# Moving the first pass of attention earlier within the second pass of the unit before

## The chip, the cores and the metric

The kernel runs on one core of one Trainium2 chip. The metric is the device time of one execution in microseconds, the median of several runs. The core's engines are TensorE (PE in the profile, its weight loads PEld), VectorE (DVE), ScalarE (ACT), GpSimd (POOL) and SyncE (SP, which issues most transfers).

## The reference, cut to what matters

A tower of four transformer layers over 4 sequences of 512 tokens and one class token (513), width 256, 16 heads of width 16. The layers differ in their attention: the tokenizer's own plain softmax attention over the 512 tokens and a linear attention (layer 0), softmax attention with rotary embedding and an ALiBi bias (layer 1), a segmented one (layer 2), softmax attention with shared key heads (layer 3). Each is followed by a mixture of experts or a feed-forward block. The change touches the three full softmax attentions, which all compute

```python
logits = jnp.einsum('bhqd,bhkd->bhqk', q, k) / math.sqrt(HEAD_DIM)   # layer 1: + min(j - i, 0) * slope * 8
attn = jax.nn.softmax(logits, axis=-1)
vals = jnp.einsum('bhqk,bhkd->bhqd', attn, v)
```

## The kernel before, in words

`stage_attn` runs three times. The first call has 512 keys (the class token is a query only, k0 = 1) and no bias; the second has 513 keys and the bias (`alibi`); the third has 513 keys and no bias. These are called the first, second and third stage here. Each works through 16 units; a unit is four heads of one sequence. Queries and keys are stored as three bf16 parts, six products of parts stacked in 96 rows.

The softmax needs each query's maximum before the exponentials. So a unit has two passes:

- **First pass** ("p1", L819 and L813): for every head and block of 128 queries TensorE multiplies queries with keys into one of two PSUM slots (`slot`), and VectorE reduces the slot to the maximum of each query (L951 without bias, L947 with bias, L934 and L929 for the last query). There are 18 such items in the first stage (512 keys at once) and 34 in the others (two halves of the keys each). A slot is used again when VectorE has reduced it (`next_slot` waits for `slot_used`).
- **Maxima** ("mm", L956 to L964, on VectorE): the maxima are negated and split into two bf16 parts. Then "mt": TensorE transposes them into the two slots (L833, L830), VectorE copies the first (L704, called by the code of "mt"), and ScalarE the second (L1051, written behind all of the step's exponentials). They become eight more rows (96 to 103) of the unit's queries.
- **Second pass** ("s2", L878, L875): for every tile of 128 keys and one head TensorE computes the transposed scores with the maxima already subtracted, into one of two PSUM tiles; in the second stage VectorE adds the bias (L1014); ScalarE takes the exponential (L1046). There are 16 tiles in the first stage, 17 in the others, the last one holding the single last key of all four heads. After four tiles TensorE multiplies with the values ("av", L795) in two halves, at the second and third tile of the next four; the last four tiles' halves come at the head of the next step ("av_last").
- **Output**: ScalarE copies the sums (OU, L1033), TensorE transposes them into the slots and VectorE normalises ("o1", L985 and L988); a second transpose and copy bring them into place ("o2", L1001).

The steps are software-pipelined: step u carries the second pass of unit u, the first pass of unit u + 1 and the output of unit u - 1. `plan` writes out by hand in which order their items stand, and TensorE and VectorE both follow that order; ScalarE and GpSimd follow only their own parts. `P0` and `P1` in `plan` say between which tiles of the second pass the items of the first pass are spread evenly: the k-th item is put out as soon as k (P1 - P0) < NI (s - P0), where s is the tile counted in halves. "mm" stands ahead of tile P1 and "mt" ahead of tile P1 + 1; "o1" stands behind tile 1, and "o2" behind tile 4 (second stage) or 7. The step before unit 0 has the first pass alone, the step of the last unit has no first pass.

Queues and waits around it: the loads of queries and keys are issued on SP four units ahead in buffers, each when the second pass of the unit four before has ended; the first item of a first pass waits for its load. GpSimd makes the bias tables of unit u + 1 (L1087, L1089) head by head in step u. "mt" on TensorE waits for the maxima (`m_ready`). The first tile of the next unit waits until all slots of the step before are used, ScalarE's copy of the maxima included.

Of the kernel before, what the change touches and what calls it, by code (L numbers as in the profile page):

```python
# [78 lines left out]
def build(nc, a, out):  # L79
    ctx = ExitStack()  # L80
    with ctx:
# [477 lines left out]
        def stage_attn(k0, alibi):  # L559
# [14 lines left out]
            N2 = (NC - over) * GH + over  # L574
# [93 lines left out]
                step(NU - 1, 1, NU // 2 - 1, NW - 1, NU // NW - 1, slots_before(NU - 1, False), False, True, True)  # L668
                step(NU, 0, NU // 2, 0, NU // NW, slots_before(NU, False), False, False, True)

            P0, P1 = 3 if alibi else 4, N2 - 2

            def plan(do1, do2, do3):
                out, n1 = [], 0
# [2030 lines left out]

        stage_qkv(0, False)
        stage_attn(1, False)
        stage_project(1024, 512, True, none)
        stage_load(prefetch_attn(1, "lin"))
# [7 lines left out]
        stage_norm()  # L2717
        stage_qkv(2, True)
        stage_attn(0, True)
        stage_project(1024, 512, False, none)  # L2720
        stage_load(prefetch_attn(3, "seg"))
# [10 lines left out]
        stage_norm()  # L2732
        stage_qkv(4, False)
        stage_attn(0, False)
        stage_project(1024, 512, False, none)
        stage_ternary(3, NL3)
# [158 lines left out]
```

## Time and profile before

| what | value |
|---|---|
| median of 3 runs | 3538.08 us (3534.01 to 3542.62) |
| profiled execution, its own time | 3544.37 us |
| its span, first to last instruction | 3542.6 us |
| mean granted TensorE clock | 0.814 |
| first stage, units 1 to 15 (159.23 to 452.44) | 293.21 us, clock 0.99 |
| second stage, units 1 to 15 (1218.61 to 1727.65) | 509.04 us, clock 0.65 |
| third stage, units 1 to 15 (2950.20 to 3324.93) | 374.73 us, clock 0.89 |

The three stretches are measured from the first copy of sums to the last, 15 units apart. The busy times of an engine say how much work it has in a stretch, not which wait ends last. A granted clock of 1.00 is 2.4 GHz and 0.50 is 1.2 GHz; values between are means over a stretch. In a row of the timeline the bracket holds the engine's idle time before the row and what ended it.

### The profile page before, as it was taken

The page shows a single profiled execution, that of the slowest core. Times are in us where ns is not written, and L with a number is a line of the kernel's source. Part 1 is how long each engine was busy: PE and PEld are TensorE (multiplying, and loading weights), DVE is VectorE, ACT ScalarE, POOL GpSimd, SP SyncE. Part 2 cuts the span into 40 slices and gives each one's busy share as a digit, 9 for nine tenths or more (in the row PEclk, how much of TensorE's full clock was granted, in tenths as well). Part 3 has the DMA queues.
Part 4 walks back from the last instruction along what each step waited for, and adds up shares of the span by engine and source line. Part 5 has one row for each costly group of instructions (what it writes and reads, how often), then busy time and mean ns, then how long its engine had stood idle before and what let it go on. Part 6 is the DMA issues. An engine that isn't in the chain of part 4 may idle for free. (4 is left out here: it accounts for less than half of the span.)

```text
span 3542.6 us, 49669 instructions
## 1 busy us (share of the span) xinstructions
PE 2584.5 (73%) x13164; PEld 1451.7 (41%) x13165; DVE 1874.3 (53%) x5111; ACT 1047.7 (30%) x1909; POOL 543.4 (15%) x495
## 2 busy tenths in 40 slices
PE   6688868667266678787799995744596458888697
PEld 3233345544143233333366664424364223333354
DVE  3577745512244676777455554895122446666543
ACT  3355532211012233333322111112132234444343
POOL 0000000230400433334100000232401200000111
PEclk9799978788668565657699997875698678788899
DMA  6322130122234211110000002000211351111000
GB/s 213 84 54 54 30 123 16 39 85 74 66 120 101 49 30 31 34 27 19 24 1 1 0 1 95 0 0 20 75 59 50 85 130 36 37 38 37 4 0 24
DMA packets 137650, 174.15 MB, mean 49 GB/s; under 512 B 20103, under 2 KB 120119, under 8 KB 136471
## 3 DMA queue, kind: packets, MB, share of 16 engines
q1 hardware_dynamic: 111702, 143.94, 14.6%
q0 software_dynamic: 13824, 16.93, 1.8%
q10 hardware_dynamic: 11968, 11.54, 1.0%
q8 instruction: 58, 0.95, 0.1%
q14 instruction: 98, 0.80, 0.1%
HBM read 108.21 MB, written 64.05 MB: 49 GB/s over the span
## 5 line engine op out<-in xcount | busy, mean ns | idle before, releaser
L1046 ACT ACTIVATE stage_E<-stage_S 128x513 f32<-128x513 f32 x800 | 470.3, 600 | 684.1 <-DVE stage_S L1014 330.1
L819 PE MATMUL stage_slot<-stage_KS,stage_QS 96*128 96x256 bf16 (+2 forms) x1280 | 439.9, 360 | 230.0 <-DMA stage_KS<-k_parts 72.2
L951 DVE TENSOR_REDUCE stage_mx<-stage_slot 128x1 f32<-128x512 f32 (+2 forms) x768 | 361.9, 510 | 119.3 <-PE stage_slot L819 110.8
L819 PEld LDWEIGHTS stage_slot<-stage_KS,stage_QS 96*128 96x128 bf16 x1280 | 128.3, 104 | 575.5 <-DVE stage_mx L947 219.4
L878 PE MATMUL stage_S<-stage_QS,stage_KS 104*128 104x257 bf16 (+1 forms) x1536 | 343.1, 318 | 17.3 <-ACT stage_E L1046 13.3
L795 PE MATMUL stage_AV<-stage_E,stage_VG 128*32 128x257 f32 (+1 forms) x3072 | 300.3, 482 | 14.8 <-ACT stage_E L1046 13.6
L947 DVE CUSTOM_DVE_ANT_0 stage_scr<-stage_slot,stage_G 128x257 f32<-128x257 f32 (+1 forms) x512 | 205.9, 423 | 113.3 <-PE stage_slot L819 82.7
L2215 PE MATMUL stage_gu<-stage_xT,FW 128*128 128x342 f32 x816 | 252.8, 453 | 0.0
L878 PEld LDWEIGHTS stage_S<-stage_QS,stage_KS 104*128 104x128 bf16 x1536 | 141.8, 108 | 126.5 <-ACT stage_E L1046 55.3
L296 PE MATMUL stage_tr<-ident,stage_ln_xn 114*128 114x114 f32 x144 | 33.0, 406 | 207.5 <-DVE stage_ln_xn L221 207.5
L2215 PEld LDWEIGHTS stage_gu<-stage_xT,FW 128*128 128x128 f32 x816 | 154.4, 191 | 67.3 <-issue 1.4
L1089 POOL TENSOR_SCALAR stage_G<-ATW,stage_SL 128x969 f32<-128x969 f32 x64 | 173.5, 2711 | 13.3 <-POOL stage_G L1089 9.3
L1014 DVE SCALAR_TENSOR_TENSOR stage_S<-ATW,stage_SL,stage_S 128x513 f32<-128x513 f32 (+3 forms) x256 | 139.9, 553 | 42.8 <-PE stage_S L878 39.4
L2232 PE MATMUL stage_py<-FW,stage_h 128*114 128x256 f32 x612 | 149.6, 380 | 11.5 <-DVE stage_ya L2383 11.0
L2042 PE MATMUL stage_bk<-FW,stage_hT 128*128 x416 | 112.5, 408 | 56.0 <-issue 38.9
L2395 DVE TENSOR_TENSOR stage_h<-stage_sg,stage_gu 128x342 f32<-128x342 f32 x102 | 52.1, 511 | 174.5 <-ACT stage_sg L2284 174.4
L357 POOL TENSOR_TENSOR H<-H,stage_tmp 114x256 f32 x72 | 52.3, 726 | 593.5 <-DVE stage_tmp L346 589.8
L2085 POOL DMA_INDIRECT stage_XN<-y_slots,stage_pos x72 | 82.7, 1149 | 391.1 <-DMA y_slots<-stage_ys 369.8
L2015 PE MATMUL stage_bk<-FW,stage_xT 128*128 x352 | 138.3, 544 | 5.1 <-issue 4.1
L2284 ACT ACTIVATE stage_sg<-stage_gu 128x342 f32<-128x342 f32 x102 | 46.6, 457 | 296.1 <-PE stage_gu L2215 296.0
L435 PE MATMUL stage_pq<-XT,ATW 128*128 x384 | 100.3, 412 | 40.2 <-ACTq L462 29.4
L427 PE MATMUL stage_pv<-ATW,stage_xb 128*114 128x512 f32 (+1 forms) x240 | 114.4, 606 | 19.8 <-DVE stage_vs L497 19.8
(292 smaller groups left out, 3980.4 us busy)
## 6 DMA issues: line engine op xcount, KB each, us to landing
stage_VG<-v_rows SPq DMA_DIRECT2D x48, 256.0 KB
stage_xs<-x_slots SPq DMA_DIRECT2D x44, 256.0 KB, 2.8
y_slots<-stage_ys ACTq DMA_DIRECT2D x44, 256.0 KB, 2.2
v_rows<-stage_vs SPq DMA_DIRECT2D x48, 228.0 KB
x_slots<-stage_zero SPq DMA_DIRECT2D x1, 10240.0 KB, 33.3
q_parts<-stage_part SPq DMA_DIRECT2D x36, 256.5 KB, 4.1
k_parts<-stage_part SPq DMA_DIRECT2D x36, 256.5 KB, 5.2
stage_QS<-q_parts SPq DMA_DIRECT2D x48, 192.4 KB
```

The lines of the kernel that those rows point to most:

```text
L427: m = e.matmul(pv[n % 2][0:qn, :], xb[:, kb, q0:q0 + qn], ATW[:, kb, 512:1024], start=kb == 0, stop=kb == KB - 1)
L795: m = e.matmul(AV[VW * j:VW * j + VW, W0 + h0:W0 + h0 + hw], VG[r][0:cn, c, VW * j:VW * j + VW], E[(r * NC + c) % 2 * GH + j][0:cn, h0:h0 ...
L819: e.matmul(ps[0:qn, 0:hw], QS[w1][0:R0, j, q0:q0 + qn], KS[w1][0:R0, j, h0:h0 + hw], start=True, stop=True).then_inc(slot_ready, 1)
L878: m = e.matmul(tile[0:cn, W0 + h0:W0 + h0 + hw], KS[w][0:R1, j, c0:c0 + cn], QS[w][0:R1, j, h0:h0 + hw], start=True, stop=True)
L947: e.tensor_tensor_reduce(scr[n % 2][0:qn, 0:hw], ps[0:qn, 0:hw], G1[0:qn, j, C0 - q0 + h0:C0 - q0 + h0 + hw], 1.0, -BIG, ALU.add, ALU.max, ...
L951: e.tensor_reduce(mx[0:qn, i, j, h:h + 1], ps[0:qn, 0:hw], AX.X, ALU.max)\
L1014: e.scalar_tensor_tensor(out=v, in0=D2[0:cn, C0:C0 + T - c0], scalar=SL[r][0:cn, j:j + 1], in1=v, op0=ALU.mult, op1=ALU.add).then_inc(sa_r ...
L1046: e.activation(E[(r * NC + c) % 2 * GH + j][0:cn, :], S2[(r * N2 + s) % 2][0:cn, W0:W0 + T], ACT.Exp, scale=HD ** -0.5).then_inc(e_ready, 1)
L1089: e.tensor_scalar(G1[:, j, :], D1[:, :], SL[r1][:, j:j + 1], None, ALU.mult)\
L2015: m = e.matmul(o, xT[r][:, kb, g, :], FW1[:, kb, bass.ds(col, GW)], start=kb == 0, stop=kb == KB - 1)
L2215: m = e.matmul(gu[slot][g][:, 0:CW], FW1[:, kb, w0:w0 + P], xT[r][:, kb, :], start=kb == 0, stop=kb == KB - 1)
L2232: m = e.matmul(y, hb[(r * NX + x) % 2][b][:, TP * j:TP * j + TP], FW2[:, x * NHB + b, :], start=b == 0, stop=b == NHB - 1)
```

## The change

One line sets where the first pass of the next unit lies within the second pass:

```diff
-            P0, P1 = 3 if alibi else 4, N2 - 2
+            P0, P1 = 2, N2 - 6
```

`N2` is the number of second-pass tiles, 16 in the first stage and 17 in the others. The items of the first pass, spread over tiles 4 to 13 (first stage), 3 to 14 (second) and 4 to 14 (third), are now spread over tiles 2 to 9, 2 to 10 and 2 to 10. "mm" moves from tile 14 to 10 in the first stage and from 15 to 11 in the others, and "mt" from 15 to 11 and from 16 to 12. All other items keep their place relative to the tiles.

## Rows read from the trace of the kernel before

**Rows 1.** The page, part 1: busy time, share of the span, instructions.
```profile
PE 2584.5 (73%) x13164; PEld 1451.7 (41%) x13165; DVE 1874.3 (53%) x5111; ACT 1047.7 (30%) x1909; POOL 543.4 (15%) x495
```

**Rows 2.** By windows: stretch, length, busy of PE, PEld, DVE, ACT, POOL, clock, DMA, GB/s.
```profile
179.09:198.93 19.84, 16.46 (x137) 6.91 (x138) 14.74 (x30) 10.77 (x19) 0.00 (x0) 1.00 0.23 54
439.67:452.44 12.77, 10.91 (x106) 4.41 (x104) 1.73 (x6) 9.54 (x18) 0.00 (x0) 1.00 0.01 3
...
1427.03:1461.35 34.32, 26.63 (x166) 10.38 (x164) 24.82 (x97) 11.82 (x20) 12.76 (x8) 0.70 0.14 31
1704.29:1727.65 23.36, 18.64 (x118) 6.23 (x116) 10.09 (x22) 10.46 (x18) 0.00 (x0) 0.63 0.00 1
...
3107.09:3131.34 24.25, 19.67 (x165) 8.80 (x164) 17.25 (x47) 11.50 (x19) 0.00 (x0) 1.00 0.20 44
3156.78:3185.57 28.79, 25.48 (x166) 10.54 (x165) 17.41 (x47) 11.49 (x19) 0.00 (x0) 0.70 0.17 37
3311.11:3324.93 13.82, 12.25 (x118) 5.24 (x116) 1.73 (x6) 10.03 (x18) 0.00 (x0) 1.00 0.01 1
```

**Rows 3.** Timeline of a first-stage unit: start, duration, engine, line, count, idle before.
```profile
181.27 0.39 PE L819 MATMUL stage_slot<-stage_KS,stage_QS 96*128 96x512 bf16 x1 [0.16 <-DVE stage_ON L988]
...
181.78 2.48 DVE L951 TENSOR_REDUCE stage_mx<-stage_slot 128x1 f32<-128x512 f32 x4 [0.23 <-PE stage_slot L819]
...
194.68 0.20 DVE L956 TENSOR_REDUCE stage_M<-stage_mx 128x20 f32<-128x40 f32 x1
...
197.05 0.60 ACT L1046 ACTIVATE stage_E<-stage_S 128x513 f32<-128x513 f32 x1 [1.01 <-PE stage_S L878]
197.68 1.02 ACT L1051 ACTIVATE stage_QS<-stage_slot 8x1028 bf16<-8x1028 f32 x1
...
197.80 1.08 PE L795 MATMUL stage_AV<-stage_E,stage_VG 128*32 128x257 f32 x16 [0.78 <-ACT stage_E L1046]
```

**Rows 4.** Groups by form, VectorE, same unit: count, busy, mean ns, idle before.
```profile
L951 DVE TENSOR_REDUCE stage_mx<-stage_slot 128x1 f32<-128x512 f32 x16 | 10.1, 685 | 1.1 <-PE stage_slot L819 1.0
```

**Rows 5.** Timeline of ScalarE, the first stage's step without a first pass.
```profile
447.67 1.69 ACT L1046 ACTIVATE stage_E<-stage_S 128x513 f32<-128x513 f32 x3 [0.30 <-PE stage_S L878]
...
450.56 0.60 ACT L1046 ACTIVATE stage_E<-stage_S 128x513 f32<-128x513 f32 x1 [0.30 <-PE stage_S L878]
```

**Rows 6.** Timeline of a third-stage unit (VectorE, ScalarE).
```profile
3109.78 2.84 DVE L951 TENSOR_REDUCE stage_mx<-stage_slot 128x1 f32<-128x257 f32 x7 [0.22 <-PE stage_slot L819]
3112.98 1.23 DVE L951 TENSOR_REDUCE stage_mx<-stage_slot 128x1 f32<-128x256 f32 x3 [0.36 <-PE stage_slot L819]
...
3127.03 0.20 DVE L956 TENSOR_REDUCE stage_M<-stage_mx 128x20 f32<-128x40 f32 x1
...
3129.34 0.60 ACT L1046 ACTIVATE stage_E<-stage_S 128x513 f32<-128x513 f32 x1 [1.41 <-PE stage_S L875]
```

**Rows 7.** Timeline of ScalarE, the third stage's step without a first pass.
```profile
3319.12 1.69 ACT L1046 ACTIVATE stage_E<-stage_S 128x513 f32<-128x513 f32 x3 [0.30 <-PE stage_S L878]
...
3322.01 1.09 ACT L1046 ACTIVATE stage_E<-stage_S 128x513 f32<-128x513 f32 x2 [0.30 <-PE stage_S L878]
```

**Rows 8.** Groups by form, VectorE, a second-stage unit.
```profile
L947 DVE CUSTOM_DVE_ANT_0 stage_scr<-stage_slot,stage_G 128x257 f32<-128x257 f32 x16 | 6.8, 425 | 3.3 <-PE stage_slot L819 3.0 <-DVE stage_mx L947 0.2
L947 DVE CUSTOM_DVE_ANT_0 stage_scr<-stage_slot,stage_G 128x256 f32<-128x256 f32 x16 | 6.7, 421 | 2.6 <-PE stage_slot L819 2.5
...
L1014 DVE SCALAR_TENSOR_TENSOR stage_S<-ATW,stage_SL,stage_S 128x129 f32<-128x129 f32 x4 | 1.4, 353 | 0.0
```

**Rows 9.** Timeline of a second-stage unit (VectorE, ScalarE).
```profile
1457.04 0.20 DVE L956 TENSOR_REDUCE stage_M<-stage_mx 128x20 f32<-128x40 f32 x1
...
1458.99 1.22 DVE L704 CAST stage_QS<-stage_slot 8x1024 bf16<-8x1024 f32 x1
...
1459.34 0.60 ACT L1046 ACTIVATE stage_E<-stage_S 128x513 f32<-128x513 f32 x1 [0.40 <-PE stage_S L875]
```

**Rows 10.** Timeline of ScalarE, the second stage's step without a first pass.
```profile
1720.14 0.60 ACT L1046 ACTIVATE stage_E<-stage_S 128x513 f32<-128x513 f32 x1 [0.61 <-DVE stage_S L1014]
...
1723.25 1.09 ACT L1046 ACTIVATE stage_E<-stage_S 128x513 f32<-128x513 f32 x2 [0.96 <-DVE stage_S L1014]
```

## The prediction

> **What bounds the kernel now.** Part 1 of the page first: no engine is near full [rows 1], so the time is lost in waits, and a wait is read in its own stage. The change touches only attention, which runs three times: plain with 512 keys (the first), with the ALiBi bias (the second), plain with 513 keys (the third). I then read the view by windows, one unit a window [rows 2]: a unit takes 19.84, 34.32 and 24.25 us. The last unit of each stage has no first pass of a following unit to carry and takes 12.77, 23.36 and 13.82 us. That step is the key to everything below: it shows what the tiles of the second pass cost when no first pass lies between them.
>
> Then the timeline of one unit. I count from the moment ScalarE copies the last unit's sums (OU); T is when the reduction of the maxima ("mm", L956) starts. In the first stage the unit starts at 179.09. Its first product of the first pass starts at 181.27 on TensorE, and the row says why not sooner: it waited for VectorE's normalisation of the unit before ("o1", stage_ON L988), which holds both slots [rows 3]. VectorE's first reduction follows at 181.78, four of them in 2.48 us, 0.62 each with nothing between. Over the whole unit the 16 wide reductions are 10.1 us of busy time with only 1.1 us of idle before them [rows 4]. So from 181.78 to T = 194.68 (15.59 after the start) VectorE is the bound, and the second pass's tiles ride along for nothing: they wait for TensorE, which waits for slots. The last exp starts at 197.05, T + 2.37, and the next unit opens at 198.93.
>
> The third stage is built alike: T = 3127.03 - 3107.09 = 19.94, the last exp at T + 2.31 [rows 6]. VectorE idles 0.36 us at a time there, where TensorE is in a half of the value product (AV). In the second stage VectorE also adds the bias to every tile: T = 1457.04 - 1427.03 = 30.01, the last exp at T + 2.30 [rows 9], and the 32 reductions have 3.3 + 2.6 = 5.9 us of idle before them [rows 8], since TensorE runs at a granted clock of 0.70 [rows 2].
>
> **The change part by part.** (a) The 18 or 34 first-pass items lie on tiles 2 to 9 instead of 4 to 13 (first stage), 2 to 10 instead of 4 to 14 (third) or 3 to 14 (second). Nothing is added or removed. (b) mm and the transposes and copies of the maxima ("mt") come four tiles sooner, at tiles 10/11 of 16 or 11/12 of 17. (c) The steps before unit 0 and of the last unit keep their order, so 15 steps of each stage change.
>
> *The earlier start is worth nothing.* The first item already waits for o1's slots, not for its place in the order, and o1 hangs on OU, which stays. TensorE now has items queued ahead of tiles 2 and 3, so the exps of those tiles come about a microsecond later; ScalarE has slack there (10.77 of 19.84 us busy). In the second stage VectorE only swaps the bias of tile 2 with two reductions.
>
> *The tail is longer.* After mt four more tiles now stand without first-pass work to hide behind. First stage: mm, two AV halves and mt fall in the same pattern, so the exp of tile 11 starts at T + 2.37, and from tile 11 to tile 15 the step without a first pass takes 450.56 - 447.67 = 2.89 us [rows 5] (same AV halves, same clock 1.00). Third stage: from tile 12, the middle one of the three at 3319.12, to tile 16, the second of the two at 3322.01, again 2.9 [rows 7]. Second stage: mt's copy on VectorE (L704, 1.22 us, ending at T + 3.17) now stands ahead of the bias of tile 12; before, only the tile without bias came behind it. Exp 12 then starts at about T + 3.6 (0.35 for the bias), exp 13 0.6 later at T + 4.2, and from 13 to 16 the step without a first pass takes 1723.25 + 0.5 - 1720.14 = 3.6 [rows 10]: last exp at T + 7.8 instead of T + 2.3, so 5.5.
>
> *T comes sooner, but less.* What shortens the first pass is only what VectorE no longer waits for. First stage: 1.1 us of idle, part of it at the head and behind the output transposes; fewer AV halves and tiles lie between, so I take 0.4 of at most 0.7, nearest to the row's own idle. Unit: 2.9 - 0.4 = **+2.5** (2.2 to 2.9). Third stage: AV halves between first-pass items go from five to three; two gaps of 0.36 make 0.7 (0 to 1.8, all five). Unit: 2.9 - 0.7 = **+2.2** (1.1 to 2.9). Second stage: four bias additions leave the phase, 0.35 each by the row of their smallest form, 1.4; the idle of 5.9 shrinks by the share of tiles (9 of 12, 1.5) or of AV halves (3 of 5, 2.4), I take 2.0. T falls by 3.4. Unit: 5.5 - 3.4 = **+2.1** (all idle gone: 5.5 - 1.4 - 5.9 = -1.8; none: +4.1).
>
> *What is moved and costs nothing.* PE's wait for the maxima (mt) holds the next tile behind it for one exp gap, as before, only four tiles sooner. The AV halves at tiles 9 and 10 cover mm as those at 13 and 14 did. SP's loads are issued at the start of a step for the unit after next; no first-pass item waits for one in the middle of a stage. POOL's bias tables start after the last exp of the unit before and fill 12.76 of 34.32 us [rows 2]; they are asked for sooner by one or two reductions and run ahead of them. ScalarE's half of mt (L1051, 1.02 us at 197.68) is written behind all exps and is not moved, so the step from one unit to the next is not shortened. Were it gone, the last AV halves still run from 197.80 for 1.08 us [rows 3], after the last exp, and hold tile 0 to the same moment.
>
> *The sum.* 14 full steps a stage and half a price for unit 0, which has no o1 and so can use the early start: 14.5 x (2.5 + 2.2 + 2.1) = 14.5 x 6.8 = 99 us. The profiled execution took 3544.37 (span 3542.6), 6 over the median of 3538.08; on it the sum is 3643, on the median **3637 us**, +2.8%.
>
> **The rivals.**
> A. *A first-pass item costs the same wherever it lies, or the gaps fill completely.* For: unit less step without first pass is 7.1 us for 18 items (0.39 each, against 0.62 on VectorE) and 10.4 for 34 (0.31), so items look cheaper than VectorE's time. At best the gaps give 14.5 x (2.2 + 1.1 - 1.8) = 22 us (3560); if the tail hid too, 0 (3538). Against: the cheapness is the tiles riding along, and the reductions are back to back already.
>
> B. *TensorE's clock stays up.* The second stage's unit runs at a mean granted clock of 0.70, a mix of 1.2 and 2.4 GHz; in the third stage a unit at 0.70 takes 28.79 us against 24.25 at 1.00 [rows 2]. If the tail, where the products of the second pass follow each other more closely, held 2.4 GHz in the second stage too, a unit there would gain between 4.5 (that pair) and 10.1 (34.32 - 24.25, the bias wholly hidden); with the middle, 7.3, and some 20 us for the slow units of the third stage, 14.5 x 7.3 + 20 = 126: 3637 - 126 = 3511. It decides from a second-stage unit under 34.32 - 4.7 = 29.6 us on, as the other two stages cost 68 together. Against: the second stage's step without a first pass has 0.63, lower than the unit with one. The Trainium skill (TensorE: Matmul & The Clock Gate, "What's actually happening") says that the throttled clock is the default and activity releases it; by that rule the tail, where TensorE has no slots to wait for, would hold the clock, and the row of 0.63 speaks against it.
>
> C. *The clock falls in more units.* The packed phase has fewer AV halves, so TensorE waits more on VectorE. If nine more units of the third stage take the slow form, 9 x 4.5 = 41 us: 3678. For: the fall shows in the first-pass phase. Against: the phase is shorter.
>
> **How the numbers follow.** Forecast 0.71, A 0.10 (half of it within 0.2%, half at 3545 to 3575), B 0.05, C 0.14. The bounds summed: 22 us at the lower end, 14.5 x (2.9 + 2.9 + 4.1) = 144 at the upper, 3560 to 3682; with C's share on top I take 3572 to 3692. Faster by over 0.2% (7 us, about what a measurement of this kernel can tell from no change): 0.05; within: 0.05; slower: 0.90.
>
> **What would show it.** Units of about 22.3, 36.4 and 26.4 us. T at 15.2, 26.6 and 19.2 after OU. The first reduction still about 2.7 after OU. After L704 four exps with nothing on VectorE but the bias; in the second stage a gap of over a microsecond ahead of exp 12. The last unit of each stage unchanged. It is wrong if T falls by as much as the tail grows (2.9 in the plain stages, 5.5 with the bias), or if the first reduction comes earlier than 2 us after OU, or if the granted clock of the second stage leaves 0.65 to 0.70.

## The result and the profile after

The changed kernel takes 3721.51 us (median of 4 runs, 3714.74 to 3724.60) against 3536.05 for the kernel before: a ratio of 1.0521, 95% interval 1.0497 to 1.0545. The direction was forecast, the size not: 3637 was predicted, and the time lies above the range. The profiled execution took 3714.74 us, 170.4 more than that of before; the medians differ by 185.5. What follows accounts for the 170.4.

Part 1 of the page after: TensorE has as many instructions as before [rows 1] and 139 us more of busy time; VectorE, ScalarE and GpSimd have no more than before. So its products became slower.

```profile
PE 2723.9 (73%) x13164; PEld 1467.3 (40%) x13165; DVE 1868.3 (50%) x5111; ACT 1043.2 (28%) x1909; POOL 543.2 (15%) x495
```

The view by windows of the changed kernel (columns as in [rows 2]), the three stages first, each from its first copy of sums to its last; then a unit at full clock and one below it in the first stage, a unit of the second and of the third, and the last unit of the second:

```profile
161.02:509.57 348.55, 283.45 (x2010) 106.04 (x2010) 209.66 (x426) 161.87 (x269) 0.00 (x0) 0.87 0.17 38
1273.11:1815.72 542.61, 423.50 (x2414) 155.33 (x2412) 352.74 (x1380) 172.63 (x284) 176.46 (x96) 0.64 0.11 25
3038.14:3495.45 457.31, 401.22 (x2414) 154.06 (x2412) 243.00 (x664) 169.42 (x285) 0.00 (x0) 0.68 0.13 29
...
161.02:183.49 22.47, 17.26 (x137) 7.00 (x138) 14.55 (x30) 10.97 (x19) 0.00 (x0) 1.00 0.21 48
183.49:207.52 24.03, 19.59 (x137) 7.41 (x138) 14.92 (x30) 10.88 (x18) 0.00 (x0) 0.86 0.21 45
1310.65:1348.29 37.64, 29.17 (x166) 10.71 (x165) 24.45 (x97) 11.58 (x20) 12.79 (x8) 0.64 0.14 29
3068.74:3102.40 33.66, 30.02 (x166) 11.29 (x165) 17.02 (x47) 11.44 (x19) 0.00 (x0) 0.59 0.14 32
1795.71:1815.72 20.01, 14.98 (x118) 5.46 (x116) 10.05 (x22) 10.46 (x18) 0.00 (x0) 0.83 0.00 1
```

The stages took 293.21, 509.04 and 374.73 us before. They are 55.3, 33.6 and 82.6 longer, 171.5 together: to one us the whole difference, so it lies in attention. In the two plain stages the granted clock fell, from 0.99 to 0.87 and from 0.89 to 0.68.

The next table is worked out from the starts of L1033 and L956 in the two traces: means over the 14 units of each stage that carry a next unit's first pass. T is counted from OU as in the prediction; the tail is the rest of the unit.

| stage | T before | T after | moved by (forecast) | tail before | tail after | moved by (forecast) |
|---|---|---|---|---|---|---|
| first | 15.79 | 16.67 | +0.88 (-0.4) | 4.25 | 7.31 | +3.06 (+2.9) |
| second | 29.90 | 27.79 | -2.11 (-3.4) | 4.79 | 9.53 | +4.74 (+5.5) |
| third | 20.94 | 22.19 | +1.25 (-0.7) | 4.84 | 9.48 | +4.64 (+2.9) |

14 x (3.94 + 2.63 + 5.89) = 174.4, less 3.35 for the second stage's last unit (23.36 before, now 20.01), gives the 171 of the stages. Forecast was 14 x 6.8 = 95. Of the 79 between them T makes 14 x (1.28 + 1.29 + 1.95) = 63 and the tail 16: 2 in the first stage, -11 in the second, 24 in the third.

Timeline of the changed kernel, first stage (columns as in [rows 3]): first T of the unit 161.02:183.49, then the unit 183.49:207.52.

```profile
176.35 0.20 DVE L956 TENSOR_REDUCE stage_M<-stage_mx 128x20 f32<-128x40 f32 x1
...
185.67 0.72 PE L819 MATMUL stage_slot<-stage_KS,stage_QS 96*128 96x512 bf16 x2 [0.70 <-DVE stage_ON L988]
...
186.17 2.69 DVE L951 TENSOR_REDUCE stage_mx<-stage_slot 128x1 f32<-128x512 f32 x4 [0.23 <-PE stage_slot L819]
...
187.52 0.61 PE L819 MATMUL stage_slot<-stage_KS,stage_QS 96*128 96x512 bf16 x1 [0.21 <-DVE stage_mx L951]
...
200.38 0.20 DVE L956 TENSOR_REDUCE stage_M<-stage_mx 128x20 f32<-128x40 f32 x1
...
202.75 1.69 ACT L1046 ACTIVATE stage_E<-stage_S 128x513 f32<-128x513 f32 x3 [1.41 <-PE stage_S L878]
...
205.64 0.60 ACT L1046 ACTIVATE stage_E<-stage_S 128x513 f32<-128x513 f32 x1 [0.30 <-PE stage_S L878]
...
206.26 1.02 ACT L1051 ACTIVATE stage_QS<-stage_slot 8x1028 bf16<-8x1028 f32 x1
```

Three steps of the prediction can be read off. The first product of the first pass still waits for VectorE's normalisation (L988), and the first reduction comes 186.17 - 183.49 = 2.68 after OU, as before (181.78 - 179.09 = 2.69). The tail is the forecast one: the exp of tile 11 at T + 2.37, then 205.64 - 202.75 = 2.89 to tile 15. And the step to the next unit is the old one: from L1051 to OU 207.52 - 206.26 = 1.26, before 198.93 - 197.68 = 1.25 [rows 3]. What differs is T: 176.35 - 161.02 = 15.33 in the unit at clock 1.00, where 15.2 was forecast, and 200.38 - 183.49 = 16.89 in the unit at 0.86. The product of 187.52 takes 0.61 us, one of the same kind took 0.39 before.

By windows of 2 us, the place where the clock falls in these two kinds of unit (first stage, then third):

```profile
185.49:187.49 2.00, 1.33 (x5) 0.47 (x5) 1.73 (x6) 0.60 (x1) 0.00 (x0) 0.97 0.53 132
187.49:189.49 2.00, 1.97 (x6) 0.82 (x7) 1.73 (x3) 0.60 (x1) 0.00 (x0) 0.50 0.72 121
...
3072.74:3074.74 2.00, 1.67 (x8) 0.67 (x9) 1.85 (x6) 0.60 (x1) 0.00 (x0) 1.00 0.13 47
3074.74:3076.74 2.00, 1.81 (x8) 0.79 (x9) 1.68 (x5) 0.60 (x1) 0.00 (x0) 0.58 0.82 133
```

It falls early in the first pass: 3.7 to 5.0 us after OU in ten of the first stage's 14 units (three lose it near 14 us, the first one never), and 6.2 to 6.7 us after OU in eleven of the third's (3.4 in the other three). Ahead of the fall shown, TensorE was never idle for longer than the 0.70 us of the row of 185.67, and busy for 1.36 and 1.33 of the first two stretches of 2 us. The unit of 161.02, with 1.33 and 1.34 there, kept its clock, so that share does not tell the two apart. Behind the fall TensorE is busy nearly all the time, with slower products, and VectorE waits for it. The groups by form say how long (VectorE, changed kernel; first stage at 1.00 and at 0.86, third stage at 0.59):

```profile
L951 DVE TENSOR_REDUCE stage_mx<-stage_slot 128x1 f32<-128x512 f32 x16 | 9.9, 683 | 1.0 <-PE stage_slot L819 1.0
...
L951 DVE TENSOR_REDUCE stage_mx<-stage_slot 128x1 f32<-128x512 f32 x16 | 10.3, 686 | 2.2 <-PE stage_slot L819 2.0
...
L951 DVE TENSOR_REDUCE stage_mx<-stage_slot 128x1 f32<-128x257 f32 x16 | 6.7, 422 | 1.8 <-PE stage_slot L819 1.6
L951 DVE TENSOR_REDUCE stage_mx<-stage_slot 128x1 f32<-128x256 f32 x16 | 6.7, 419 | 3.0 <-PE stage_slot L819 3.0
```

At full clock the idle is that of before (1.1 [rows 4]); below it, 2.2. In the third stage it is 4.8; the kernel before has 2.8 there at full clock (unit 3107.09:3131.34):

```profile
L951 DVE TENSOR_REDUCE stage_mx<-stage_slot 128x1 f32<-128x257 f32 x16 | 6.8, 424 | 1.3 <-PE stage_slot L819 1.0
L951 DVE TENSOR_REDUCE stage_mx<-stage_slot 128x1 f32<-128x256 f32 x16 | 6.7, 421 | 1.5 <-PE stage_slot L819 1.3
```

In the third-stage unit of the changed kernel the clock does not come back before the unit ends, so the tail suffers too. Four of the stage's 14 units are like that; in the other ten the clock comes back 3.7 to 4.0 us before the end, and the tail takes 8.7 to 8.9 us. Timeline, third stage, unit 3068.74:3102.40:

```profile
3091.16 0.20 DVE L956 TENSOR_REDUCE stage_M<-stage_mx 128x20 f32<-128x40 f32 x1
...
3097.68 1.17 ACT L1046 ACTIVATE stage_E<-stage_S 128x513 f32<-128x513 f32 x2 [0.96 <-PE stage_S L878]
```

T is 3091.16 - 3068.74 = 22.42, and 3102.40 - 3091.16 = 11.24 follow; 7.2 would have at full clock (2.9 + 4.3, the 3131.34 - 3127.03 of [rows 2, 6]).

The second stage, unit 1310.65:1348.29, timeline and groups by form:

```profile
1338.68 0.20 DVE L956 TENSOR_REDUCE stage_M<-stage_mx 128x20 f32<-128x40 f32 x1
1340.74 1.22 DVE L704 CAST stage_QS<-stage_slot 8x1024 bf16<-8x1024 f32 x1
1342.26 1.09 ACT L1046 ACTIVATE stage_E<-stage_S 128x513 f32<-128x513 f32 x2 [1.54 <-DVE stage_S L1014]
1345.37 1.09 ACT L1046 ACTIVATE stage_E<-stage_S 128x513 f32<-128x513 f32 x2 [0.74 <-DVE stage_S L1014]
```
```profile
L947 DVE CUSTOM_DVE_ANT_0 stage_scr<-stage_slot,stage_G 128x257 f32<-128x257 f32 x16 | 6.8, 424 | 3.1 <-PE stage_slot L819 3.1
L947 DVE CUSTOM_DVE_ANT_0 stage_scr<-stage_slot,stage_G 128x256 f32<-128x256 f32 x16 | 6.7, 420 | 2.3 <-PE stage_slot L819 2.3
```

The gap ahead of exp 12 is there (1.54 us), that exp starts at T + 3.58 (forecast 3.6), and the last one, 0.55 into the pair at 1345.37, at T + 7.2 (forecast 7.8). But the idle before the 32 reductions only fell from 5.9 [rows 8] to 5.4, where I had taken 2.0 off it; with the four bias additions (1.4) that makes 1.9 of the measured 2.11. The clock of this unit is back at 1.00 only 33.8 us after OU, 5.8 us behind T.

### The profile page after: what moved, and what is told of

Its sections match the earlier page's. It is cut to its first block and busy times, and to the rows that moved or that the text cites. A ratio compares the mean times of both kernels' runs of the same rounds, so it can differ in the third digit from the quotient of the medians.

```text
span 3712.9 us, 49669 instructions
## 1 busy us (share of the span) xinstructions
PE 2723.9 (73%) x13164; PEld 1467.3 (40%) x13165; DVE 1868.3 (50%) x5111; ACT 1043.2 (28%) x1909; POOL 543.2 (15%) x495
## 5 line engine op out<-in xcount | busy, mean ns | idle before, releaser
L819 PE MATMUL stage_slot<-stage_KS,stage_QS 96*128 96x256 bf16 (+2 forms) x1280 | 471.7, 395 | 233.6 <-DMA stage_KS<-k_parts 71.0
L878 PE MATMUL stage_S<-stage_QS,stage_KS 104*128 104x257 bf16 (+1 forms) x1536 | 373.3, 346 | 20.8 <-ACT stage_E L1046 16.7
L795 PE MATMUL stage_AV<-stage_E,stage_VG 128*32 128x257 f32 (+1 forms) x3072 | 325.3, 518 | 30.9 <-ACT stage_E L1046 30.9
L795 PEld LDWEIGHTS stage_AV<-stage_E,stage_VG 128*32 128x32 f32 x3072 | 83.5, 128 | 121.3 <-issue 114.7
L985 DVE RECIPROCAL stage_rec<-stage_slot 114x16 f32<-114x16 f32 x96 | 20.2, 211 | 219.2 <-PE stage_slot L840 218.7
L427 PE MATMUL stage_pv<-ATW,stage_xb 128*114 128x512 f32 (+1 forms) x240 | 114.9, 607 | 20.5 <-DVE stage_vs L497 20.3
```

Of the source, the lines that this page charges most:

```text
L427: m = e.matmul(pv[n % 2][0:qn, :], xb[:, kb, q0:q0 + qn], ATW[:, kb, 512:1024], start=kb == 0, stop=kb == KB - 1)
L795: m = e.matmul(AV[VW * j:VW * j + VW, W0 + h0:W0 + h0 + hw], VG[r][0:cn, c, VW * j:VW * j + VW], E[(r * NC + c) % 2 * GH + j][0:cn, h0:h0 ...
L819: e.matmul(ps[0:qn, 0:hw], QS[w1][0:R0, j, q0:q0 + qn], KS[w1][0:R0, j, h0:h0 + hw], start=True, stop=True).then_inc(slot_ready, 1)
L878: m = e.matmul(tile[0:cn, W0 + h0:W0 + h0 + hw], KS[w][0:R1, j, c0:c0 + cn], QS[w][0:R1, j, h0:h0 + hw], start=True, stop=True)
```

## The experiments

Twelve kernels, each compared with runs of the kernel before on the same chip. Stage lengths are those of the table in the profile section, 293.2, 509.0 and 374.7 us before, with the clock in brackets; each is that of one profiled execution. The same text does not always give the same length: the first stage of e9, unchanged, took 298.3, and the third stages of e9 and e12, with the same edit, took 363.8 and 370.2. So 5 or 6 us in one stage tell nothing by themselves.

**The two halves of the change, one at a time.**

```diff
-            P0, P1 = 3 if alibi else 4, N2 - 2
+            P0, P1 = 2, N2 - 2
```

> Half of the change: the first pass begins at tile 2 (P0 = 2) but ends where it ended before (P1 = N2 - 2), so there is no longer tail. From the first copy of sums to the last the stages took 293, 509 and 375 us before and 349, 543 and 457 after. Theory 'head' (items ahead of tiles 2 and 3 push the first halves of the value product back, TensorE thins out at the head of the unit and its clock falls there): the clock of the plain stages falls as after the change (0.87 and 0.68) and they take about 305 and 415 us, the second about 505. Theory 'packing' (the clock falls because the items stand closer together): items are thinner here than before, the clock stays at 0.99 and 0.89, stages 293, 509, 375 within 5 us.

3576.9 us, 1.0135 (1.0087 to 1.0184). Stages 294.5 (1.00), 510.8 (0.64), 415.9 (0.75). By windows, first and third stage:

```profile
160.22:454.74 294.52, 240.12 (x2010) 100.75 (x2010) 207.96 (x426) 161.81 (x269) 0.00 (x0) 1.00 0.20 45
...
2933.67:3349.52 415.85, 359.21 (x2414) 150.61 (x2412) 246.23 (x664) 172.21 (x284) 0.00 (x0) 0.75 0.14 32
```

With the first stage's clock at 1.00 the earlier start gains nothing; T is 15.90 there instead of 15.6, so it costs 0.3. The 41 us of the third stage come with the clock: one of its units held it and took 24.22, as before (24.25 [rows 2]), the others 25.8 to 31.5.

```diff
-            P0, P1 = 3 if alibi else 4, N2 - 2
+            P0, P1 = 3 if alibi else 4, N2 - 6
```

> The other half: the first pass begins where it began before (tile 4, with bias 3) and ends six tiles short (P1 = N2 - 6), so the items stand closer than in either kernel and the tail is there. Theory 'head': the clock is that of before, only the tail is paid, stages about 329, 575 and 410 us. Theory 'packing': the clock falls at least as far as after the change, the plain stages take 349 and 457 us or more.

3683.4 us, 1.0415 (1.0361 to 1.0469). Stages 347.4 (0.89), 545.8 (0.62), 429.7 (0.75). The first stage's units alternate between 23.4 us with T = 15.42 and 24.4 with T = 16.8; in the third, 27.5 with T = 20.2 and up to 33.5 with T = 22.2. So the early end alone brings the long tail of all three stages, and it brings the clock down in the first stage, which the early start alone doesn't. The third stage's clock falls by either half: that stage is 41 and 55 us longer, and 83 by both. The 41 hold no longer tail; the 55 and the 83 hold one, forecast at 14 x 2.9 = 41.

**Filling TensorE.** Products of the second pass are issued more than once, onto the same tile, with the same result; nothing else is changed. First on the changed kernel, for every tile ahead of the maxima:

```diff
+            fill = 4 if alibi else 2
...
-                                    m = e.matmul(tile[0:cn, W0 + h0:W0 + h0 + hw], KS[w][0:R1, j, c0:c0 + cn],
+                                    for _ in range(fill if do1 and s < P1 else 1):
+                                        m = e.matmul(tile[0:cn, W0 + h0:W0 + h0 + hw], KS[w][0:R1, j, c0:c0 + cn],
```

> The changed kernel with TensorE kept busier: in steps with a first pass each second-pass product ahead of mm is issued twice over the same tile (four times in the stage with the bias), which leaves the values as they are. Theory 'clock' (the time beyond the forecast is the fallen clock): granted clock back at about 1.00 in the plain stages, units 22.4 and 26.4 us as forecast for a full clock, stages about 326 and 383 us; the second stage gains too, under 500 us; total near 3560. Rival 'order' (VectorE and TensorE wait on each other in the packed phase at any clock): the extra products only add work, stages at 349 and 457 us or longer, total over 3715.

3781.7 us, 1.0686 (1.0642 to 1.0730): the total is of no use, since four products a tile make the second stage 103 us longer than in the changed kernel, where under 500 us had been expected of it. So in the stage with the bias the fill shows nothing of the clock's price. The plain stages do. By windows: first stage, third stage, one third-stage unit; and that unit's T on VectorE's timeline (the edit shifts the line).

```profile
160.29:494.00 333.71, 274.76 (x2290) 128.80 (x2290) 208.41 (x426) 163.12 (x269) 0.00 (x0) 0.99 0.17 40
3133.93:3565.29 431.36, 366.45 (x2722) 174.23 (x2720) 240.68 (x664) 169.43 (x284) 0.00 (x0) 0.86 0.14 32
3314.50:3341.24 26.74, 22.22 (x188) 11.24 (x187) 17.12 (x47) 11.38 (x20) 0.00 (x0) 1.00 0.18 41
```
```profile
3333.93 0.19 DVE L959 TENSOR_REDUCE stage_M<-stage_mx 128x20 f32<-128x40 f32 x1
```

More work on TensorE made the first stage 15 us and the third 26 shorter than in the changed kernel; the third misses the expected 383, since nine of its 14 units still lose the clock. Most of the first stage's units take 22.8 to 22.9 us (forecast 22.3), the third-stage unit at full clock 26.74 with T = 3333.93 - 3314.50 = 19.43 (forecast 26.4 and 19.2). Where the clock is held, a unit is within about 0.6 us of the forecast; the third-stage units that still lose it take 29.5 to 32.4, and two more, of 34.0 and 35.1, hold a stall of 3 to 4 us besides (last section).

The same fill on the kernel before, where more tiles (14 to 15 instead of 10 to 11) stand ahead of the maxima:

```diff
+            fill = 4 if alibi else 2
...
+                                    for _ in range(fill if do1 and s < P1 else 1):
```

> The kernel before with the same extra products ahead of mm (twice, with bias four times). Theory 'clock': the slow units of the third stage go, about 350 us instead of 375, the first stage stays at 293, the second runs at a clock well over 0.65 and loses 50 us or more: total 3420 to 3490. Rival 'order': the clock is no limit of the units and the extra products cost up to 0.2 us a tile, 16 tiles, 45 steps: 3538 to 3680.

3576.7 us, 1.0106 (1.0065 to 1.0147). Stages 305.7 (1.00), 527.9 (0.94), 384.3 (0.96). By windows, a second-stage unit:

```profile
1268.92:1303.16 34.24, 27.98 (x256) 17.85 (x255) 25.52 (x97) 11.80 (x19) 12.79 (x8) 1.00 0.14 33
```

It takes 34.24 us at clock 1.00, 34.32 at 0.70 before. The time expected by theory 'clock' (3420 to 3490 us, second stage 50 us shorter, third about 350) did not come, though the second stage's clock rose to 0.94. Either the extra products take what the clock gives there, or the clock does not bound that stage; this run does not tell which. The first stage is 12.5 us longer, 0.9 for each full unit, though its clock was 0.99 already: the extra products aren't free, and e3's times hold some of that.

**Where in the first pass the fill helps.** On the changed kernel, plain stages only, three tiles issued three times; early (tiles 2 to 4) and late (6 to 8):

```diff
+            FILL = (2, 3, 4)
...
+                                    for _ in range(3 if do1 and not alibi and s in FILL else 1):
```

> The changed kernel, plain stages only: the products of tiles 2, 3 and 4, those that stand ahead of the unit's first value product, are issued three times over the same tile; the second stage is as changed. Theory 'head' (the clock falls because the first value product comes 7.3 to 9.6 us after the copy of sums instead of 4.4 to 5.0 and TensorE is thin until then): the granted clock of the first stage is back over 0.95 and its units at 22.3 to 22.9 us, the third's over 0.8 with units at 26.4 to 27 in those that hold the clock; stages about 330 and 400 us. Rival 'whole phase' (thin all through the packed phase): the clock stays at 0.87 and 0.68, stages at 349 and 457 us or longer.

```diff
+            FILL = (6, 7, 8)
...
+                                    for _ in range(3 if do1 and not alibi and s in FILL else 1):
```

> The same number of extra products, but on tiles 6, 7 and 8, behind the first value products. Theory 'head': the clock falls as after the change (0.87 and 0.68) since the head is as thin as there, and the extra products at the low clock make the plain stages longer than 349 and 457 us. Rival 'whole phase': the clock rises here as much as with the head filled.

3690.9 us, 1.0440 (1.0411 to 1.0469), and 3716.1, 1.0511 (1.0482 to 1.0541). By windows, first and third stage of the early fill, then of the late one:

```profile
161.31:501.33 340.02, 277.13 (x2178) 119.92 (x2178) 206.80 (x426) 161.97 (x269) 0.00 (x0) 0.95 0.17 39
3049.97:3470.41 420.44, 346.22 (x2582) 153.01 (x2580) 241.52 (x664) 169.37 (x284) 0.00 (x0) 0.89 0.14 32
```
```profile
161.41:510.04 348.63, 289.38 (x2178) 121.81 (x2178) 211.19 (x426) 162.01 (x269) 0.00 (x0) 0.92 0.16 38
3055.28:3495.22 439.94, 374.10 (x2582) 163.83 (x2580) 243.08 (x664) 169.33 (x284) 0.00 (x0) 0.79 0.13 31
```

The early fill gives back more: T is 15.3 to 15.9 in the first stage's units, and 20.3 to 20.9 in the third. With it the early fall is gone. No unit of the first stage loses the clock before 14.4 us after OU, none of the third before 16.7; ten and all 14 lose it later, about where the tail begins, so the stages stay 10 and 20 us over the expected 330 and 400. By windows, the first unit of the first stage, up to its fall and in it:

```profile
161.31:175.31 14.00, 11.21 (x72) 5.49 (x72) 11.13 (x22) 5.61 (x10) 0.00 (x0) 1.00 0.35 76
176.31:179.31 3.00, 3.00 (x25) 0.80 (x22) 1.33 (x6) 1.04 (x2) 0.00 (x0) 0.50 0.00 0
```

With the late fill the clock falls 3.8 to 4.7 us after OU in eight units of the first stage, which alternate between T = 15.7 and 17.8, and 4.1 to 5.2 us after OU in all of the third, where T is 22.3. So what TensorE does at the head of the unit bears on whether the clock falls there. How, is not shown: with the late fill, first-stage units of the same text alternate between keeping the clock and losing it, so the order alone does not decide.

**The start alone, one tile later and one sooner, on the kernel before** (plain stages; in the second kernel the bias stage starts at tile 4 instead of 3):

```diff
-            P0, P1 = 3 if alibi else 4, N2 - 2
+            P0, P1 = 3 if alibi else 5, N2 - 2
```

> The kernel before with the first pass one tile later in the plain stages (P0 = 5, end as before; the second stage unchanged). By the step that the first reduction is held by the slots and not by its place, tile 4 now comes sooner and the reductions start a little later: T later by 0 to 0.6 us, first stage 293 to 302 us. The first value product comes sooner, so by theory 'head' the third stage's clock rises over 0.89 and its slow units become fewer: 375 us or down to 355. By the rival 'whole phase' (items packed closer than before) its clock falls and it takes 380 us or more. Total 3515 to 3560.

```diff
-            P0, P1 = 3 if alibi else 4, N2 - 2
+            P0, P1 = 4 if alibi else 3, N2 - 2
```

> The kernel before with the first pass one tile sooner in the plain stages (P0 = 3) and one later in the second (P0 = 4), end as before. By the step that the earlier start is worth nothing: first stage 293 to 296 us at the clock of before, second within 5 us of 509. By theory 'head' the third stage lies between before (375, clock 0.89) and the start at tile 2 (416, clock 0.75).

3565.7 us, 1.0091 (1.0066 to 1.0115), with stages of 298.0 (0.98), 508.9 (0.64), 389.5 (0.83); and 3579.6, 1.0125 (1.0090 to 1.0160), with 299.4 (0.99), 527.9 (0.60), 388.6 (0.83). One tile either way costs the third stage 14 us, by the number of its units that lose the clock: those that hold it take 24.25 and 24.15, as before. The medians confirm the direction (31 and 44 us over the kernel before). So the clock doesn't answer to the start in one direction; in e8 the bias stage lost 19 us with a later start.

**The value product's place.** In the changed kernel the first value product lies 7.3 to 8.3 us after OU in the first stage (before: 4.35), 8.7 to 9.6 in the third (5.0). A theory was that TensorE loses its clock for want of that product. Here the halves come one tile sooner, first in the kernel before, then in the changed one:

```diff
-                    if s % GH in (1, 2) and s > GH and do2:
-                        out.append(("av", s // GH - 1, s % GH - 1))
+                    if s % GH in (0, 1) and GH <= s < GH * (NC - over) and do2:
+                        out.append(("av", s // GH - 1, s % GH))
```

> The kernel before with the two halves of the value product one tile sooner (first and second tile of the next four instead of second and third), in all three stages. Theory 'clock, by the first value product': it starts at about 3.3 instead of 4.4 and 5.0 us, the third stage's clock rises over 0.89, 355 to 375 us; a half now waits for the exponential just ahead of it, up to 0.3 us a tile group, so the first stage takes 293 to 300 us. Rival 'order': that wait costs more than the clock gives, total over 3550.

```diff
-            P0, P1 = 3 if alibi else 4, N2 - 2
+            P0, P1 = 2, N2 - 6
...
-                    if s % GH in (1, 2) and s > GH and do2:
-                        out.append(("av", s // GH - 1, s % GH - 1))
+                    if s % GH in (0, 1) and GH <= s < GH * (NC - over) and do2:
+                        out.append(("av", s // GH - 1, s % GH))
```

> The changed kernel with the halves of the value product one tile sooner. Theory 'clock, by the first value product': it starts 1.4 to 2 us sooner than 8.3 and 8.9, the granted clock of the first stage rises from 0.87 to over 0.93 and of the third from 0.68 to over 0.75; stages under 340 and 440 us. Rival 'packing': the items are as close as in the changed kernel, the clock stays at 0.87 and 0.68 and the stages at 349 and 457.

3626.1 us, 1.0248 (1.0216 to 1.0281), with stages of 301.0 (0.97), 535.6 (0.58), 436.6 (0.70); and 3782.4, 1.0684 (1.0646 to 1.0721), with 359.9 (0.86), 563.7 (0.62), 492.4 (0.61). By windows, the third stage of the second kernel:

```profile
3070.30:3562.68 492.38, 427.35 (x2414) 163.54 (x2412) 241.31 (x664) 170.82 (x284) 0.00 (x0) 0.61 0.12 27
```

The product did come sooner: at 3.0 and 3.7 us in the first kernel, at 6.1 to 7.4 and 6.9 to 7.7 in the second. The clock is lower all the same, in all three stages of both kernels, if by only 0.01 in the first stage of the second. So the theory falls: a sooner value product alone does not hold the clock.

**Keeping the clock in the kernel before.** Its third stage has a clock of 0.89, so a sparing fill may pay: three tiles of that stage issued twice; then also six tiles of the second stage.

```diff
+            FILL = (7, 8, 9) if k0 == 0 and not alibi else ()
...
+                                    for _ in range(2 if do1 and s in FILL else 1):
```

> The kernel before with the products of tiles 7, 8 and 9 issued twice in the third stage alone, where the clock of its slow units falls (behind the output transposes). Theory 'clock': the fill costs 0.2 us a unit and the slow units of 28 to 30 us go, third stage about 355 us instead of 375 at a clock over 0.95, total about 3518. Rival: the fall comes whatever these tiles hold, third stage 375 to 390, total 3535 to 3555.

```diff
+            FILL = () if k0 else (3, 4, 5, 6, 7, 8) if alibi else (7, 8, 9)
...
+                                    for _ in range(2 if do1 and s in FILL else 1):
```

> The kernel before with the products of tiles 7, 8 and 9 issued twice in the third stage, which took it from 374.7 to 363.8 us at a clock of 0.98, and those of tiles 3 to 8 twice in the second, whose clock falls about 6 us into the unit, at the output transposes. Theory 'clock': the second stage's clock rises well over 0.65 and its units fall from 34.3 towards 31 to 32.5 us, 470 to 490 us instead of 509; total 3485 to 3515. Rival: six extra products at the low clock only add work, 0.4 us a tile, second stage 509 to 535 and total 3530 to 3560.

3531.0 us, 0.9985 (0.9968 to 1.0001), and 3525.1, 0.9977 (0.9960 to 0.9993). By windows, the third stage of the first kernel and the second of the second:

```profile
2950.38:3314.19 363.81, 301.28 (x2498) 140.53 (x2498) 243.76 (x664) 170.78 (x284) 0.00 (x0) 0.98 0.16 37
```
```profile
1217.72:1712.78 495.06, 391.23 (x2582) 172.85 (x2580) 360.96 (x1380) 176.17 (x285) 178.08 (x96) 0.76 0.12 27
```

The third stage nearly holds its clock (TensorE is busy for 301 us, 317 before, with 84 products more) and is 11 us shorter, where 20 had been expected; its units take 24.1 to 26.1, none the 28.8 of [rows 2]. In the second kernel, with the same fill there, one unit takes 30.5 and the stage 370.2 (0.94). The ratio of the first kernel is worth 5 us, and its interval reaches no change. The second kernel is the fastest one seen, by about as much as can be told from no change. Its second stage is 14 us shorter, not the 20 to 40 expected: in the mean T comes 1.7 sooner (28.2), but 1.1 of that is given back in the tail (5.9 for 4.8), and 5.4 us are its last unit alone (17.96 for 23.36).

## Why the prediction was wrong, point by point

- **The earlier start is worth nothing**: so it was (2.68 against 2.69; e1, with 0.3 lost in the first stage). e1 also cost 41 us in the third stage, a cost by the clock that the step didn't price.
- **The tail is longer**: right where the clock held: +3.06 for +2.9 in the first stage, and +4.74 for +5.5 in the second, which had 0.6 too much. In the third, +4.64 for +2.9: its products ran at 0.50 there, up to the unit's end in four units and to 3.7 to 4.0 us before it in ten.
- **T comes sooner, but less**: this is the step that failed. It took T from the kernel before at that kernel's clock (1.00 in the plain units read) and let only VectorE's idle shrink. T rose instead, by 0.88 and 1.25, with the clock at 0.87 and 0.68. In the second stage, where the clock stayed, the term for the idle was mis-sized: 0.5 of 5.9 us went, not 2.0. Why so little, no run tells.
- **What is moved and costs nothing**: the step to the next unit (1.26 for 1.25) is as said; the last unit of the second stage was not "unchanged" but 3.35 shorter, at 0.83 instead of 0.63.
- **Rival C** named the mechanism, a falling clock in the packed phase, and sized it at nine units of the third stage and 41 us. In fact all 14 full units of that stage fell (T 21.8 or more), and all but the first of the first stage's took over 23 us. Its chance of 0.14 was too small, and its argument against, a shorter phase, was not worth the weight: e1, with the phase longer, loses the third stage's clock as well.
- **Rival A** is refuted by the unit of 22.47 at full clock, which has 1.0 of the 1.1 us of idle left, **rival B** by a second stage that stays at 0.64, with over half of the tail still at 0.50 in the unit shown. The Trainium skill (TensorE: Matmul & The Clock Gate, "What's actually happening") has it that the throttled clock is the default and that activity releases it. The trace agrees as far as e3 and e5 go: more products took the first stage's clock from 0.87 to 0.99 (e3) and the third's from 0.68 to 0.89 (e5). The tail, which that rule was weighed for, did not decide here: in most units of the changed kernel the clock falls ahead of it, and in three of the first stage, as in e5, it falls at the head of the tail.

So the 171 us are: some 95 for the longer tail less what T gives, as forecast, which the units at full clock bear out (22.47 us as changed, 26.74 with e3's fill); some 72 over the forecast in the two plain stages, whose clock fell, 14 x (3.94 - 2.5) = 20 in the first and 14 x (5.89 - 2.2) = 52 in the third; 14 x (2.63 - 2.1) = 7 for mis-sized terms in the second, less the 3.35 of its last unit. That the 72 are products at the lower clock is shown for the 41 that e3's fill gave back (15 and 26); for the rest it is argued, from the units of one kernel that differ in their clock. **Open** is what in the order makes the clock fall. It isn't packing alone (e1 and e8 lose it in the third stage with a longer phase), nor the early start alone (e1 keeps it in the first stage, e2 loses it with the old start, e7 with a later one), nor the late value product alone (e10, e11).

## What to carry to other kernels

When work is moved out of the end of a pipelined step, price the end from a step that has no such work; here that read 2.9 us and 2.9 us came. Then ask of every duration that the sum takes over, above all TensorE's, at what granted clock its row ran and whether the new order leaves TensorE as busy there: here, where the products fit between other waits, a move of one tile took half the clock from more units of a stage. A short repeat of products in the phase where the clock falls is a cheap test of that cause, and of little use as a cure.

## What the hardware showed that was not expected

- How near to the edge the clock lay: one tile's shift of the first pass in either direction took the third stage's clock from 0.89 to 0.83 and cost 14 us (e7, e8).
- A full clock that is bought with extra products gained the second stage nothing: a unit took 34.24 us at 1.00, with its tiles' products issued four times (e4), and 34.32 at 0.70. What a full clock without them would give it, no run shows.
- The clock falls without a long pause: in the changed kernel's unit of 183.49 the longest idle of TensorE between OU and the fall was 0.70 us.
- A stage can stall on issue though its own instructions are unchanged. In e5 the second stage has the instructions of the changed kernel, but two of its units, four apart, took 45 us instead of 37.5. By windows and on TensorE's timeline:

```profile
1381.22:1426.78 45.56, 32.10 (x166) 11.54 (x165) 24.46 (x97) 11.60 (x20) 20.26 (x10) 0.61 0.11 25
```
```profile
1419.61 1.08 PE L797 MATMUL stage_AV<-stage_E,stage_VG 128*32 128x257 f32 x6 [3.78 <-issue]
```

TensorE stood 3.78 us with nothing to wait for but issue. The row is the first product of the next step, and the loop over the units, whose text holds four of them, has just gone back to its start. Part 3 of the page, e5 and then the changed kernel, has more packets in the queue that brings instructions:

```profile
q8 instruction: 77, 1.26, 0.1%
```
```profile
q8 instruction: 58, 0.95, 0.1%
```

Stalls of 3 to 4 us stand at this place, at the end of the fourth and the eighth unit, in e3, e4, e5 and e6, which have 104, 106, 77 and 77 packets, and in none of the ten kernels with 58 or 59. They make most of the difference between the second stages of e5 and e6 (562 and 559 us) and that of the changed kernel (543), and they lengthen e3 and e4. That the longer program causes them is argued from this, not shown by a run of its own.
